# Two expert stages: stacked biases in the round format, inner activations turned by halves, next weights between the halves

### What does this kernel compute?

```python
def _L0_ffn_ref(hidden_states, gate_w1, gate_b1, gate_w2, gate_b2, W1, b1, W2, b2, TW1, Tb1, TW2, Tb2):
    x = hidden_states
    h = jax.nn.relu(jnp.einsum('bsh,oh->bso', x, gate_w1) + gate_b1)
    g = jnp.einsum('bso,eo->bse', h, gate_w2) + gate_b2
    g = g.mean(axis=1)
    mW1 = W1 + jnp.einsum('be,efh->bfh', g, TW1)
    mb1 = b1 + g @ Tb1
    mW2 = W2 + jnp.einsum('be,ehf->bhf', g, TW2)
    mb2 = b2 + g @ Tb2
    u = jax.nn.gelu(jnp.einsum('bsh,bfh->bsf', x, mW1) + mb1[:, None, :])
    out = jnp.einsum('bsf,bhf->bsh', u, mW2) + mb2[:, None, :]
    return out
...
    for ei in range(e):
        h = jax.nn.gelu(xf @ W1[ei] + b1[ei], approximate=False)
        y = h @ W2[ei] + b2[ei]
        mask = (idxf == ei).astype(xf.dtype)
        out = out + y * (gf * mask)[:, None]
```

### What does the change do?

The bias rows lie three times on the partitions (at 0, 32 and 64): the rounded rows, what the rounding left of them, and the rounded rows again. The turned gates have a rounded copy at 0 and 32 and their low part at 64, so that one F32R product of 96 rows is the sum of the three products; the mask of the second stage needs only 64 rows. GpSimd makes these rows, at two points of the program. In layer 1 the last expert finishes the first hidden half with all its products before it begins the second one; the transposes of the first half stand before the last two products of the second, and those of the second half inside the first unit of layer 2, between the products that need only the high part of the activations and the ones that need the low part. ScalarE and VectorE convert half 0 of the next unit between the two halves of the activation. The output bias opens its PSUM group in F32R ahead of the first unit of layer 2.

```diff
@@ -143,6 +143,7 @@
 BIAS1, BIAS2 = (0, F), (F, F + DIM)
+BIAS_AT = (0, 32, 64)
 NROWS = F + DIM
@@ -297,7 +298,7 @@
         vecs = sb("vecs", NVECS)
-        bias_rows = sb("bias_rows", NROWS)
+        BR = stack.enter_context(nc.sbuf_tensor("bias_rows", [P, NROWS + P], F32R))
         x = sb("x", DIM)
@@ -381,8 +381,11 @@
         U = cut(work, 0, F)
-        HG, HM, GT = cut(pbuf, 0, KT, TOK), cut(pbuf, 256, KT, B * E), cut(pbuf, 304, TOK)
-        MASKT = cut(pbuf, 0, TOK)
+        HG, HM = cut(pbuf, 0, KT, TOK), cut(pbuf, 256, KT, B * E)
+        G3T = BR[:, NROWS:]
+        rows_raw = cut(pbuf, 2048, NROWS)
+        G3, M3 = cut(pbuf, 1024, 96), cut(pbuf, 1024, 64)
+        gtok, mask = G3[:, 0:E + 1], M3[:, 0:E]
@@ -505,7 +508,10 @@
                     sync.wait_ge(ev("y_ps"), 1)
-                    sync.dma_start(bias_rows[0:E, :], rows_in[E + 1:2 * E + 1, :]).then_inc(ev("rows2_in"), 16)
+                    for at in BIAS_AT[0:2]:
+                        for raw, (lo, hi) in ((work, BIAS1), (xn, BIAS2)):
+                            sync.dma_start(raw[at:at + E, 0:hi - lo], rows_in[E + 1:2 * E + 1, lo:hi])\
+                                .then_inc(ev("rows2_in"), 16)
...
                             pool.dma_start(vecs[:, :], vecs_in.partition_broadcast(P)).then_inc(ev("vecs_in"), 16)
-                            pool.dma_start(bias_rows[0:E + 1, :], rows_in[0:E + 1, :]).then_inc(ev("rows_in"), 16)
                             pool.dma_start(gatew, gate_in).then_inc(ev("gatew_in"), 16)
+                    pool.wait_ge(ev("ctx_lo"), CHUNKS)
+                    pool.memset(rows_raw[0:96], 0.0).then_inc(ev("rows_zero"), 1)
+                    pool.wait_ge(ev("rows_zero"), 1)
+                    for at in BIAS_AT:
+                        pool.dma_start(rows_raw[at:at + E + 1, :], rows_in[0:E + 1, :]).then_inc(ev("rows_in"), 16)
+                    pool.wait_ge(ev("rows_in"), 16 * len(BIAS_AT))
+                    pool.tensor_copy(BR[0:96, 0:NROWS], rows_raw[0:96]).then_inc(ev("rows_hi"), 1)
+                    pool.wait_ge(ev("rows_hi"), 1)
+                    lows = BR[32:64, 0:NROWS]
+                    pool.tensor_tensor(lows, rows_raw[32:64], f32(lows), ALU.subtract).then_inc(ev("rows_split"), 1)
+                    pool.wait_ge(ev("rows_split"), 1)
+                if n == 2:
+                    pool.memset(G3, 0.0).then_inc(ev("g3_zero"), 1)
+                if n == 8:
+                    pool.memset(M3, 0.0).then_inc(ev("m3_zero"), 1)
                 if n == 5:
...
                         keep_w(1, p)
+                    pool.wait_ge(ev("rows2_in"), 4 * 16)
+                    for n, (raw, (lo, hi)) in enumerate(((work, BIAS1), (xn, BIAS2))):
+                        for m, at in enumerate(BIAS_AT[0:2]):
+                            pool.tensor_copy(BR[at:at + E, lo:hi], raw[at:at + E, 0:hi - lo]).then_inc(ev("rows2_hi"), 1)
+                            pool.wait_ge(ev("rows2_hi"), 2 * n + m + 1)
+                        lows = BR[at:at + E, lo:hi]
+                        pool.tensor_tensor(lows, raw[at:at + E, 0:hi - lo], f32(lows), ALU.subtract)\
+                            .then_inc(ev("rows2_split"), 1)
+                        pool.wait_ge(ev("rows2_split"), n + 1)
                 if n == 7:
@@ -585,7 +618,7 @@
-            def hidden(n, func):
+            def hidden(n, func, following):
...
                     act.activation(U[:, hf * 512:(hf + 1) * 512], bank(4 + hf), func).then_inc(ev("u_ready"), 1)
-                for hf in range(2):
+                    if hf == 1:
+                        keep_w_hi(following, [0])
                     act.wait_ge(ev("uT_ps"), 2 * n + hf + 1)
@@ -729,10 +763,11 @@
                     act.wait_ge(ev("gT_ps"), 1)
-                    act.copy(GT[0:E + 1, :], bank(3)[0:E + 1, 0:TOK]).then_inc(*tick("gT_sb"))
+                    act.copy(G3T[0:96, :], bank(3)[0:96, 0:TOK]).then_inc(*tick("gT_sb"))
             keep_w_hi("f2b")
-            hidden(0, ACT.Gelu_apprx_tanh)
-            for e in range(E):
+            hidden(0, ACT.Gelu_apprx_tanh, "f2e0")
+            keep_w_hi("f2e0", [1])
+            for e in range(1, E):
                 keep_w_hi(f"f2e{e}")
@@ -847,7 +882,7 @@
             act.wait_ge(*made("maskT_ps"))
-            act.copy(MASKT[0:E, :], bank(0)[0:E, 0:TOK]).then_inc(*tick("maskT_sb"))
+            act.copy(G3T[0:64, :], bank(0)[0:64, 0:TOK]).then_inc(*tick("maskT_sb"))
             for n, (hf, k) in enumerate(QUARTERS):
@@ -855,8 +890,9 @@
             keep_w_hi("m2e0")
-            hidden(1, ACT.Gelu)
-            for e in range(1, E):
+            hidden(1, ACT.Gelu, "m2e1")
+            keep_w_hi("m2e1", [1])
+            for e in range(2, E):
                 keep_w_hi(f"m2e{e}")
@@ -906,9 +942,11 @@
-            def use_hidden(n):
+            def use_hidden(n, following):
                 for hf in range(2):
+                    if hf == 1:
+                        keep_w_lo(following, [0])
                     dve.wait_ge(ev("uh_sb"), 2 * n + hf + 1)
@@ -1075,16 +1113,23 @@
                 if e == 0:
-                    dve.tensor_copy(gtok[0:NQ, 0:E], gmix[0:NQ, 0, :]).then_inc(ev("gtok_ready"), 1)
-                    dve.tensor_copy(gtok[NQ:P, 0:E], gmix[NQ:P, 1, :]).then_inc(ev("gtok_ready"), 1)
-                    dve.tensor_copy(gtok[:, E:E + 1], c_("ones")[:, 0:1]).then_inc(ev("gtok_ready"), 1)
+                    dve.wait_ge(ev("g3_zero"), 1)
+                    dve.tensor_copy(gtok[0:NQ, 0:E], gmix[0:NQ, 0, :])
+                    dve.tensor_copy(gtok[NQ:P, 0:E], gmix[NQ:P, 1, :])
+                    step(dve.tensor_copy(gtok[:, E:E + 1], c_("ones")[:, 0:1]))
+                    dve.tensor_copy(G3[:, 32:].rearrange("p (n e) -> p n e", n=2)[:, :, 0:E + 1], bc(gtok, 1, 2))\
+                        .then_inc(ev("gtok_ready"), 1)
                 if e >= 2:
                     keep_w_lo(f"f1e{e}")
+                if e == 3:
+                    dve.wait_ge(*made("gT_sb"))
+                    dve.tensor_tensor(G3T[64:96, :], bank(3)[64:96, 0:TOK], f32(G3T[64:96, :]), ALU.subtract)\
+                        .then_inc(*tick("gT_lo"))
             keep_w_lo("f2b")
-            use_hidden(0)
+            use_hidden(0, "f2e0")
             for n in range(E + 1):
                 if n < E:
-                    keep_w_lo(f"f2e{n}")
+                    keep_w_lo(f"f2e{n}", (0, 1) if n else [1])
                 dve.wait_ge(ev("y_ps"), n + 1)
@@ -1137,6 +1182,8 @@
                     step(dve.reciprocal(rinv1, z1s))
+                    dve.wait_ge(ev("rows2_split"), 2)
                     dve.tensor_tensor(RSEL, bc(rinv1, 2, 32), bc(c_("ownhead"), 1, ROWT), ALU.mult)\
@@ -1263,7 +1310,9 @@
             step(dve.tensor_reduce(rsel, req, AX_X, ALU.max))
-            dve.tensor_scalar(mask, req, rsel, None, ALU.is_equal).then_inc(*tick("mask_ready"))
+            dve.wait_ge(ev("m3_zero"), 1)
+            dve.tensor_scalar(M3.rearrange("p (n e) -> p n e", n=2)[:, :, 0:E], bc(req, 1, 2), rsel, None, ALU.is_equal)\
+                .then_inc(*tick("mask_ready"))
             dve.wait_ge(*made("mask_ready"))
@@ -1279,11 +1328,11 @@
             keep_w_lo("m2e0")
-            use_hidden(1)
+            use_hidden(1, "m2e1")
             for n in range(E + 1):
...
                 if 1 <= n < E:
-                    keep_w_lo(f"m2e{n}")
+                    keep_w_lo(f"m2e{n}", (0, 1) if n > 1 else [1])
                 dve.wait_ge(ev("y_ps"), m + 1)
@@ -1580,24 +1629,44 @@
-            def layer1(u, e, biases=None):
-                if e == E - 1:
-                    for hf in range(2):
-                        pe.matmul(bank(4 + hf), biases, bias_rows[0:biases.shape[0], 512 * hf:512 * (hf + 1)],
-                                  start=False, stop=False)
+            def layer1(u, e):
...
                         for n, (a, z) in enumerate(TERMS):
-                            last = k == 1 and n == 2 and e == E - 1
                             mm = pe.matmul(bank(4 + hf), XS[a][:, e, k, :], w_slot(z, p)[:, hf * 512:(hf + 1) * 512],
-                                           start=u == "m1e0" and k == 0 and n == 0, stop=last)
-                            if last and hf == 0:
-                                mm.then_inc(ev("pre_ps"), 1)
+                                           start=u == "m1e0" and k == 0 and n == 0, stop=False)
                     return mm
                 split_products(u, products)
+            def turn_hidden(n, hf):
+                pe.wait_ge(ev("u_ready"), 2 * n + hf + 1)
+                for t in range(4):
+                    mm = pe.transpose(bank(6 + hf)[:, t * P:(t + 1) * P], U[:, (4 * hf + t) * P:(4 * hf + t + 1) * P], ident)
+                mm.then_inc(ev("uT_ps"), 1)
+            def last_of_layer1(u, stage, biases):
+                for hf in range(2):
+                    pe.matmul(bank(4 + hf), biases, BR[0:biases.shape[0], 512 * hf:512 * (hf + 1)],
```

(82 more changed lines are left out.)

### Where does the old version spend its time?

How to read it: one execution, slowest core, us unless ns; L and a number is a source line. 1 busy time by engine, 2 the same in 40 slices (tenths; PEclk the granted TensorE clock), 3 DMA queues, 4 the chain that set the end, 5 groups by cost and what they waited for, 6 DMA issues and landing times.

```text
span 484.3 us, 8758 instructions
## 1 busy us (share of the span) xinstructions
PE 463.4 (96%) x3640; PEld 396.6 (82%) x3640; DVE 265.3 (55%) x459; ACT 239.8 (50%) x427; POOL 109.6 (23%) x101
## 2 busy tenths in 40 slices
PE   8999999999999999999879999999999899889997
PEld 8887989899997989899866768996666798768697
DVE  2656223354336131312346998956777475469896
ACT  2567233353536333231045867737788171147772
POOL 1120000001000000000110856967000000019695
PEclk9999999999999999999999999999999999999999
DMA  8915400007000020000099999990000192164000
GB/s 286 399 67 199 173 2 1 1 0 238 24 0 1 7 83 0 2 1 1 0 374 370 316 307 420 407 411 5 3 1 1 32 424 104 51 261 175 0 1 12
DMA packets 13079, 62.53 MB, mean 129 GB/s; under 512 B 1295, under 2 KB 3727, under 8 KB 7280
## 3 DMA queue, kind: packets, MB, share of 16 engines
q1 hardware_dynamic: 11024, 54.27, 29.6%
q0 software_dynamic: 2016, 7.70, 4.5%
HBM read 61.84 MB, written 0.13 MB: 128 GB/s over the span
## 4 chain that ended last, share of the span: by engine, by line
PE 79%; DVE 8%; ACT 5%; issue 3%; POOL 3%; DMA 0%; DVEq 0%; ACTq 0%; POOLq 0%
PE W L1430 19%; PE W L1386 15%; PE W L1595 9%; PE W L1646 7%; PE W L1682 3%; PE W L1727 3%; PE W L1403 3%; PE W L1744 2%; POOL w_lo L535 2%; PE W L1309 2%; PE W L1452 2%; PE W L1338 1%; POOL small L544 1%; PE W L1669 1%; PE W L1587 1%
## 5 line engine op out<-in xcount | busy, mean ns | idle before, releaser
L1430 PE MATMUL W<-probs_turned_hi,ctx_split_hi 128*128 128x256 f32 x256 | 72.8, 285 | 2.5 <-issue 2.5
L1430 PE MATMUL W<-probs_turned_hi,ctx_split_lo 128*128 128x256 f32 x256 | 72.4, 283 | 0.0
L1430 PE MATMUL W<-probs_turned_lo,ctx_split_hi 128*128 128x256 f32 x256 | 72.4, 283 | 0.0
L544 POOL TENSOR_TENSOR small<-small,const 128x1 f32<-128x1 f32 (+2 forms) x10 | 7.0, 696 | 232.1 <-DVE small L1014 122.1
L941 DVE TENSOR_TENSOR probs_turned_lo<-W,probs_turned_hi 128x512 fp32r<-128x512 f32 x32 | 20.6, 687 | 64.9 <-ACT probs_turned_hi L644 64.9
L1430 PEld LDWEIGHTS W<-probs_turned_hi,ctx_split_hi 128*128 128x128 f32 x256 | 49.1, 192 | 3.7 <-issue 3.3
L1646 PE MATMUL W<-w_hi,acts 128*128 128x256 f32 x272 | 49.9, 285 | 1.0 <-DVE acts L913 1.0
L535 POOL TENSOR_TENSOR w_lo<-arena,w_hi 128x320 fp32r<-128x320 f32 x32 | 42.1, 1329 | 33.1 <-ACT w_hi L586 32.9
L1430 PEld LDWEIGHTS W<-probs_turned_lo,ctx_split_hi 128*128 128x128 f32 x256 | 49.1, 192 | 0.2
L1430 PEld LDWEIGHTS W<-probs_turned_hi,ctx_split_lo 128*128 128x128 f32 x256 | 49.1, 192 | 0.0
L906 DVE TENSOR_TENSOR w_lo<-arena,w_hi 128x704 fp32r<-128x704 f32 (+1 forms) x36 | 46.2, 1319 | 4.7 <-ACT w_hi L586 4.3
(11 more groups left out here) (368 smaller groups left out, 871.0 us busy)
## 6 DMA issues: line engine op xcount, KB each, us to landing
arena<-units_dram SPq DMA_DIRECT2D x22, 1024.0 KB, 11.5
ctxmem<-units_dram SPq DMA_DIRECT2D x16, 1024.0 KB, 13.0
fixed<-units_dram SPq DMA_DIRECT2D x6, 1024.0 KB, 6.4
pbuf<-ctx_dram POOLq DMA_DIRECT2D x4, 512.0 KB, 5.1
ctxmem<-ctxT_dram SPq DMA_DIRECT2D x8, 256.0 KB, 12.0
ctxmem<-ctx_dram SPq DMA_DIRECT2D x2, 1024.0 KB, 15.3
scr<-ctx_dram POOLq DMA_DIRECT2D x3, 512.0 KB, 4.6
vecs<-vectors_dram POOLq DMA_DIRECT2D x1, 1040.0 KB, 8.0
```

The source lines that it names most:

```text
L1430: mm = pe.matmul(ps, CXN[a][:, t, c * P:(c + 1) * P], PT[z][:, t, :], start=(t == 0 and n == 0), stop=(t == KEYT - 1 and n == 2))
```

### How fast was the old version?

| | us |
|---|---|
| median of 3 runs | 486.03 (484.92 to 486.31) |
| the profiled execution | 486.11, span 484.3 |
| TensorE busy | 463.4 (96%), granted clock 1.000 |
| VectorE, ScalarE, GpSimd busy | 265.3 (55%), 239.8 (50%), 109.6 (23%) |
| output-bias products of the first expert stage, on the chain that ended last | 0.62 |

### What was expected?

TensorE was taken to bound both expert stages, with VectorE as close a limit. First stage 1.2 plus 0.2 from the output bias, last stage 1.8 less 0.6, together 2.6 us less: 483.4 us, range 481.6 to 485.5.

### Faster or slower?

About level: a run takes 0.39% less time than it did.

The changed kernel took 483.18 us (median of 20 runs), the kernel before 485.39 us in its 20 runs on the same chip: a ratio of 0.9961, 95% interval 0.9947 to 0.9975, so 1.9 us (1.2 to 2.6) less; the two medians lie 2.2 us apart.

What follows compares the result with a forecast made beforehand.

Steps and rivals of the forecast that it cites:

- the two 512-wide bias products: Layer 1, each expert stage, TensorE's path: full fp32 at 1.91 us becomes two products totalling 0.46 us.
- the output bias: First stage: most of its 0.62 us leaves TensorE's path; 0.2 us counted in the total.
- The order by halves: Inner turn fills TensorE while ScalarE and VectorE work; first product group ends at same distance or 0.5 us later.
- the last expert's low halves: First stage: with the bias gone TensorE waits for them; closing product at about 287.7 instead of 289.14.
- VectorE's added work: First stage: low part of turned gates and wider copies take back some 0.3 us, leaving about 1.2.
- The pace of layer 2: After the first product group, VectorE's pace rules the rest of the layer; two subtractions take 2.54 us per expert.
- The last stage: Last expert stage: start moves from 454.78 to about 452.8; counted as 1.8 us less 0.6.
- the load of the activation's table: Last stage: it keeps about 0.2 us of the earlier start.
- the conversion of the next weights between the halves: Ahead of second hidden half: up to 0.5 us later; worst case holds up both engines, 487.0 us (slower: 0.06).
- GpSimd's splitting of the first bias rows: GpSimd: splitting of bias rows lies in its idle time.

### Why was the prediction right?

**What was forecast.** 483.4 us with a range of 481.6 to 485.5, 2.6 us less than the 486.03 us measured before. Measured: 483.18 us against 485.39 in runs side by side, 1.9 us less (interval 1.2 to 2.6); a second set gave 482.01 against 485.76, 3.6 us less (2.8 to 4.4). In the profiles the two expert stages are 3.08 us shorter (64.69 to 63.16 and 57.23 to 55.68 us). A stage is measured here from its opening, GpSimd's power for the norms ahead of it, to the same power behind it, or to the last addition to x. That the total came so near is in part luck: several of its terms were off, and their errors offset each other.

**The main cause: the bias products of layer 1 in the round format.** The forecast put most of the gain on the two 512-wide bias products of each stage, from 1.91 us to 0.46 us on TensorE's path. That held: with the stacked biases alone and the old order, the two stages were 3.04 us shorter (in a second run 3.02). The chain of waits showed the two products at 0.47 us in the first stage and at 0.66 in the last. A plain float32 product of 512 columns took 0.96 us of the chain (1.91 / 2), one in the round format 0.23 us (19.34 / 84): a factor of 4.1. The Trainium skill, page "FP8 and Floating Point Precision", section "TensorE Precision Notes", says that true FP32 takes four passes through the array; the trace agrees. In the last stage the gain is that term alone: 1.91 less 0.66 is 1.25 us, and with the biases alone that stage was 1.25 us shorter. So the forecast's 0.46 us was 0.2 us too low there; why the products took 0.66 is open. In the first stage 1.44 us (1.91 less 0.47) and 0.50 us for the output bias (0.63 us before, 0.13 with the biases alone, by the starts of the products) make 1.94, and 1.79 were left at the end. The 96 stacked rows cost no more than a full product with its 128 (0.47 us for two, against 0.23 for one), so three split terms of 9 rows each fitted into one product.

**The order by halves: nearly nothing.** The forecast let it fill TensorE but give back up to 0.5 us in the first unit of layer 2. Alone it brought 0.62 us by the stages, not 1.2 as was expected before that run; on top of the biases it brought 0.1 us, 0.31 gained in the last stage and 0.24 lost in the first. The two do not add up because of the first stage, ahead of the expert units of layer 2: alone the new order brought the first of them 0.84 us forward, on top of the biases it put it 0.14 us back (37.98 us from the opening against 37.84). There TensorE's wait of 0.52 us for the last expert's low half is new, and the output bias, 0.63 us in plain float32, costs only 0.13 us in the round format, so little is left to hide. How the difference divides between the two was not tried by itself.

**A step that was wrong in its reason.** The forecast said that in the first stage TensorE, once rid of the bias, would wait for the last expert's low halves, which caps the gain. In the changed kernel it does wait, for 0.52 us until 287.38, and the closing product of the first hidden half came 1.39 us sooner, where 1.4 was forecast (289.14 to about 287.7), or 1.2 with VectorE's added work. But getting rid of the bias does not bring that wait by itself. With the biases alone the 12 products of layer 1's last expert ran in 2.99 us without a gap, the closing product came 1.42 us sooner, and the whole stage was 1.79 us shorter instead of 1.53. It is the new order, which wants both weight halves for the first hidden half, three products in and not six.

**A term that was mis-sized: VectorE's added work.** In the first stage it was to take back 0.3 us. The low part of the turned gates took 0.29 us, but three operations later VectorE began the next expert's activations at the same distance from the start of the stage as before (276.93 - 256.39 = 20.54 us against 276.71 - 256.18 = 20.53), and so it did with the run of low halves that holds the last expert's (284.96 - 256.39 = 28.57 against 284.72 - 256.18 = 28.54). Cost: none.

**The pace of layer 2.** The forecast had VectorE set it and counted no loss for it in the first stage. There the changed kernel lost 0.34 us between the first expert unit and the end of the stage (25.18 against 24.84 us; with the biases alone 25.07), and the chain of waits has GpSimd, not VectorE: its low halves follow each other in 1.50 us (22.43 / 15), 2.99 for an expert, against 2.94 for TensorE's products. VectorE's two subtractions and its addition to x come to as much (2.55 and 0.42 us). What offset this was the output bias, 0.50 us where 0.2 was counted.

**The last stage.** Forecast: the closing product 2.0 us sooner, 0.2 kept by the load of the activation's table and 0.6 lost by the first unit and VectorE's pace, so 1.2. Measured: 1.92 us sooner, and 1.55 us left at the end. All of the loss lies ahead of the second unit of layer 2, which begins 1.54 us sooner (458.21 - 423.22 = 34.99 us from the opening, against 36.53 for 458.01 + 23.54 / 8 before), so the pace behind it cost nothing. The table load ended at 452.20 us and the activation began at 452.22, 0.56 us behind the start of the closing product where it was 0.43 before: 0.13 us kept. The other 0.25 us went by the end of the first unit, where 0.6 was feared.

**What the conversion of the next weights between the halves is worth.** It was forecast as a cost. With the weights behind both halves instead, the kernel took 486.03 us, as much as before (ratio 0.9999, interval 0.9982 to 1.0017), and its two stages were 2.93 us longer than with the whole change; TensorE then waited 0.9 us in each stage for the next unit's low half. So the new order needs this conversion between the halves; what it costs the second half's activations by itself was not measured.

**Elsewhere.** Between the expert stages the whole change cost 0.12 us (103.67 against 103.55). GpSimd's splitting of the first bias rows began after 37.56 us of idle time, as forecast.

### What carries over to other kernels?

Look for the few products left in plain float32 in a stage bound by TensorE. Here two bias products of 512 columns in each of two stages, and one of 256 in the first, were worth 3.0 us of 485, more than the reordering around them, and split terms with few rows can be stacked on the partitions into one product. When an order is changed so that a result closes sooner, ask which inputs it now needs sooner, and who makes them. When a result depends on half a per cent, compare stages between instructions that both kernels have: the two expert stages came back within 0.02 us where whole executions differed by 2 us. Take more than one trace even so: the part between them was 104.84 us in one trace and 103.65 in another of the same kernel.

### What did the runs show of the hardware?

The start of an execution has no fixed length. GpSimd's power that opens the first expert stage stands at 256.39 us in one profile of the changed kernel and at 254.83 in the other, and the difference is there within the first 16 us. The chains of waits, first the one and then the other:

```profile
7.89 4.90 PE W L1387 x32
...
15.30 5.87 PE W L1435 x24
```

```profile
7.40 3.84 PE W L1387 x32
...
13.74 5.89 PE W L1435 x24
```

From the second of these products on, both take 241.09 us to the opening of the first expert stage. The 32 products ahead took 4.90 us in the one and 3.84 in the other, at a granted clock that both profiles give as 1.00; the reason is open.

VectorE's and GpSimd's subtractions of one half, 704 and 320 columns, stretch each other. The timeline of the changed kernel, last stage:

```profile
433.06 0.88 POOL L541 TENSOR_TENSOR w_lo<-arena,w_hi 128x320 fp32r<-128x320 f32 x1 [9.29 <-ACT w_hi L619]
433.08 1.60 DVE L942 TENSOR_TENSOR w_lo<-arena,w_hi 128x704 fp32r<-128x704 f32 x1 [1.44 <-ACT w_hi L619]
...
455.61 0.89 DVE L942 TENSOR_TENSOR w_lo<-arena,w_hi 128x704 fp32r<-128x704 f32 x1 [0.74 <-ACT w_hi L619]
455.66 1.58 POOL L541 TENSOR_TENSOR w_lo<-arena,w_hi 128x320 fp32r<-128x320 f32 x1 [2.40 <-ACT w_hi L619]
```

Both pairs began within 0.05 us of each other. In the first GpSimd was ahead and took 0.88 us, and VectorE took 1.60; in the second VectorE was ahead and took 0.89 us, and GpSimd took 1.58. So the one that begins first is not held up, and the other takes 0.7 us longer. That they take turns at something they share is only argued; no run here tests it.
